# Looking up 13 embedding tables by one-hot matmul instead of 11 in a DLRM tower, with a new order of the steps behind them

## The chip, the cores and the metric

The kernel runs on one core of a Trainium2 chip. The metric is the device time in microseconds; lower is better. The engines are PE (TensorE, matmuls), DVE (VectorE), ACT (ScalarE), POOL (GpSimd, which here issues the gathers) and SP (SyncE, which issues the other transfers).

## The reference

A recommendation tower: for each of 512 samples, 26 embedding rows are looked up, all pairwise dot products of the 27 features (26 rows and the dense input) are formed, and three dense layers follow.

```python
e = jnp.stack([tbl_0[ids[:, 0]], ..., tbl_25[ids[:, 25]]], axis=1)   # 512 x 26 x 128
T = jnp.concatenate([r_dense[:, None, :], e], axis=1)                # 512 x 27 x 128
Z = jnp.einsum('bnd,bmd->bnm', T, T)
z = Z[:, iu0, iu1]                                                   # 351 pairs above the diagonal
h = jnp.concatenate([z, r_dense], axis=1)                            # 512 x 479
h = jnp.maximum(h @ W_top1 + b_top1, 0.0)                            # 512 x 512
h = jnp.maximum(h @ W_top2 + b_top2, 0.0)                            # 512 x 256
y = h @ W_top3                                                       # 512 x 1
```

All is float32. Six tables have 1000 rows, eleven have 1250, eight have 12500 and one 125000.

## The kernel before

**Two ways to look up a row.** Eleven small tables (`SELECTED`, the six of 1000 rows and five of 1250) are read whole into SBUF and selected by matmul. A table is laid out on 125 partitions with 8 or 10 rows on each; such a row position is called a place here (`PLACES`, `CHUNK0` counts them over the tables, 98 in all). For each place DVE builds a one-hot matrix of 125 x 512 (L516), and PE multiplies it by the table's high part (L629) and low part (L631), adding up in a bank of `sums`. ACT makes the high part by a cast (L417, step `load_in`), DVE the low part by a subtraction (L508), and ACT copies the sum to `featT` (L449). For the last selected table only samples 0 to 255 are done in this stage; its other half, `select_late`, comes in two parts later (L640). The other 15 tables (`GATHERED`) are gathered: for each of four tiles of 128 samples and each such table POOL issues one indirect DMA of 128 rows into `rows` (L387), 60 in all. The buffers of `rows` are two tiles deep.

**Row groups.** Gathered rows must be transposed. Step `rows` takes a group of up to four tables of one tile (L652 on PE), and ACT copies it to `featT` (L465). There are four groups to a tile, 16 in all, numbered 0 to 15; the fourth of each tile (3, 7, 11, 15) has three slots.

**Products and the layers.** Step `products` forms the pairwise products of 32 samples in 32 small matmuls into one of four `gram` banks (L674); P1[2] is the third of the four batches of tile 1. ACT and DVE each copy two quadrants of every batch out (L399). When a tile's four batches are out, DVE's `pack` transposes them (L562, L568) and DVE and ACT (`pack_act`) pack the narrow columns (L405). `pairsT` transposes a packed tile on PE (L702), ACT casts it to a high part (L481) and DVE subtracts the low part (L576). `dense` and `layer1` (L690, L714, L719) work on a pair of tiles, `layer2` (L736, L741) and `scores` (L749, L751) follow. The three loads of weights go through the same `load_in` as the tables (`weights_in` 0 to 2); the third is w2, which lands where one-hots stood.

**Order.** PE, DVE and ACT each walk the one list `SCHEDULE` and take their part of every step, strictly in that order; semaphores tie them. In the list the selection of table k is followed by a row group from k = 2 on, so nine groups stand among the eleven selections; the rest is written out by hand. SP loads table n once the low part of table n - 3 is made. POOL issues gather after gather, and each waits for a number of finished places:

```python
def behind_pe(gather):
    return min(12 * gather // 5 - 12, CHUNK0[-1])
```

DVE clears the unused slots of `featT` behind its last one-hot (L543); the first products wait for it.

Of the kernel before, what the change touches and what calls it, by code (L numbers as in the profile page):

```python
# [16 lines left out]


SELECT_PARTS = 125
SELECTED_COUNT = 11  # L20
SELECTED = sorted((f for f in range(TABLES) if ROWS[f] <= 1250), key=lambda f: ROWS[f])[:SELECTED_COUNT]
GATHERED = [f for f in range(TABLES) if f not in SELECTED]
PLACES = [ROWS[f] // SELECT_PARTS for f in SELECTED]
MAX_PLACES = max(PLACES)
CHUNK0 = [sum(PLACES[:k]) for k in range(SELECTED_COUNT + 1)]
ROW0_AT = {n: at for at, n in enumerate(sorted(set(PLACES)))}
# [61 lines left out]
WEIGHT_COLS = CHUNKS1 * HIDDEN1 // 2  # L88
LOADS = SELECTED_COUNT + WEIGHT_LOADS

# [18 lines left out]
def raw_landed_at(n):  # L109

    return sum(32 if m < SELECTED_COUNT else 16 for m in range(n % RAW_BUFFERS, n + 1, RAW_BUFFERS))

# [10 lines left out]
def schedule():  # L123

    order = [("keep_warm", WARM_UP_PRODUCTS[0])] + [("spread_ids", k) for k in range(SPREAD_FIRST)]
    order.append(("keep_warm", WARM_UP_PRODUCTS[1]))  # L130
    for k in range(SELECTED_COUNT):
        if k == 4:
            order.append(("dense_high", 0))
        order += [("select", k), ("rows", 1 if k >= ROWS_BEHIND else 0)]

    P0, P1, P2, P3 = ([("products", BATCHES * t + n) for n in range(BATCHES)] for t in range(TILES))
    row = ("rows", 1)
    order += [
        ("weights_in", 0), ("dense_low", 0),
        ("select_late", 0), P0[0], row, ("weights_in", 1),  # L140
        ("select_late", 1), P0[1], P0[2], row,
        P0[3], ("pack", 0), P1[0], P1[1], row,
        ("pack_act", 0), ("weights_in", 2), P1[2],
        P1[3], ("pack", 1), ("pairsT", 0), ("dense", 0), row,
        P2[0], ("pack_act", 1), P2[1], ("pairsT", 1),
        P2[2], row, ("layer1", 0),
        P2[3], ("pack", 2), row, ("dense", 1), row,
        P3[0], ("pack_act", 2), P3[1], ("pairsT", 2),
        P3[2], P3[3], ("pack", 3), ("pack_act", 3), ("layer2", 0),
        ("pairsT", 3), ("scores", 0), ("layer1", 1), ("layer2", 1), ("scores", 1),  # L150
    ]
    group = 0
    for step, n in order:
        if step == "rows":
            for group in range(group, group + n):
                yield step, group
            group += n > 0
        else:
            yield step, n


SCHEDULE = list(schedule())
assert [n for step, n in SCHEDULE if step == "rows"] == list(range(GROUPS * TILES))


def build(nc, idx, ids_by_table, dense_t, tables, w1, w2, b2, w3, out):
# [3 lines left out]
    with ExitStack() as ctx:  # L170
        def sb(name, shape, dt=fp32):
            return ctx.enter_context(nc.sbuf_tensor(name, shape, dt))
# [19 lines left out]
        products = sb("products", [P, 2, MOVING, SLOTS])  # L192
        ids_16 = sb("ids_16", [SELECTED_COUNT, B], mybir.dt.int16)
        ids_16_stored = nc.dram_tensor("ids_16_stored", (SELECTED_COUNT, B), mybir.dt.int16).ap()
# [601 lines left out]
```

## Time and profile before

| | us |
|---|---|
| three runs: median | 115.38 |
| three runs: lowest, highest | 113.27, 115.77 |
| the profiled execution | 116.56 |
| its span, first to last instruction | 113.7 |
| busy: PE / DVE / ACT / POOL | 101.1 / 81.4 / 69.7 / 68.4 |

The profile shows one execution. Its span is shorter than its device time by what lies around the instructions. Busy times are shares of different stages: the selection of tables, then the products with the first layer, then the end of the layers. So the instructions are read in order of time as well. The number in square brackets behind an instruction is the idle time of its engine just before it, with what ended that.

### The profile page before, as it was taken

The numbers are of one execution on the slowest core, as the hardware profiler recorded it, in microseconds if no ns is written. First come the engines' busy times: TensorE is split into PE (matmuls) and PEld (weight loads), VectorE is DVE, ScalarE is ACT, GpSimd is POOL, SyncE is SP. The second block draws the span as 40 slices with busy tenths as digits, with TensorE's granted clock in tenths as the row PEclk, the third lists the DMA queues.
The fourth block names the chain that finished last, engine by engine and source line by source line (L and its number), as shares of the span: only waits on it lengthen the run. The fifth ranks groups of instructions, "written<-read, shape, count | busy, mean of one in ns | idle before, by whom it ended". The sixth has DMA issues, their size and how long they took to land.

```text
span 113.7 us, 2576 instructions
## 1 busy us (share of the span) xinstructions
PE 101.1 (89%) x965; PEld 84.7 (74%) x965; DVE 81.4 (72%) x202; ACT 69.7 (61%) x130; POOL 68.4 (60%) x67
## 2 busy tenths in 40 slices
PE   4989896999969997999999949997699967999992
PEld 4837674778757885888899739996599956988970
DVE  4579969899699999999876835859932565871230
ACT  5268543989998577834468923897562558551411
POOL 2778778777787777877777776777777100000000
PEclk9999999999999999999999985999769999999999
DMA  2996999999999999646311111221112100000000
GB/s 67 284 248 130 254 255 251 260 223 206 218 184 229 185 216 230 196 161 200 77 52 46 50 48 46 59 62 50 48 49 66 32 0 0 6 0 0 0 0 0
DMA packets 6243, 13.33 MB, mean 117 GB/s; under 512 B 2212, under 2 KB 3374, under 8 KB 6232
## 3 DMA queue, kind: packets, MB, share of 16 engines
q1 hardware_dynamic: 4168, 9.20, 34.3%
q0 software_dynamic: 1920, 3.94, 14.1%
q8 instruction: 7, 0.11, 0.4%
q10 hardware_dynamic: 144, 0.05, 0.2%
q14 instruction: 4, 0.03, 0.1%
HBM read 13.17 MB, written 0.01 MB: 116 GB/s over the span
## 4 chain that ended last, share of the span: by engine, by line
PE 47%; DMA 23%; ACT 8%; issue 7%; DVE 6%; SPq 5%; POOL 3%; POOLq 0%; DVEq 0%
DMA rows<-tbl,idx_sb 11%; PE gram L674 10%; PE sums L629 8%; DMA raw<-tbl 7%; PE sums L631 7%; PE sums L714 5%; DMA ids_stored<-ids 4%; PE rowsT L652 4%; POOL rows L387 3%; PE sums L719 3%; ACT table_h L417 2%; PE rowsT L736 2%; ACT featT L465 2%; SPq L350 2%; PE mlpT L736 2%
## 5 line engine op out<-in xcount | busy, mean ns | idle before, releaser
L387 POOL DMA_INDIRECT rows<-tbl,idx_sb x60 | 67.6, 1127 | 19.3 <-issue 11.3
L629 PE MATMUL sums<-onehot,table_h 125*128 125x512 f32 (+1 forms) x96 | 37.4, 394 | 2.8 <-DVE onehot L516 2.3
L516 DVE TENSOR_SCALAR onehot<-ids_rel 125x512 fp32r<-125x512 f32 x98 | 35.1, 429 | 1.3 <-ACT ids_rel L430 1.3
L631 PE MATMUL sums<-onehot,table_l 125*128 125x512 f32 (+1 forms) x96 | 36.1, 380 | 0.0
L629 PEld LDWEIGHTS sums<-onehot,table_h 125*128 125x128 f32 x96 | 18.0, 188 | 8.8 <-DVE onehot L516 4.3
L631 PEld LDWEIGHTS sums<-onehot,table_l 125*128 125x128 f32 x96 | 18.1, 188 | 3.0
L674 PE MATMUL gram<-featT 128*64 128x52 f32 x512 | 19.2, 239 | 0.9 <-ACT featT L465 0.9
L674 PEld LDWEIGHTS gram<-featT 128*64 128x64 f32 x512 | 18.0, 154 | 2.3 <-ACT featT L465 1.1
L465 ACT COPY featT<-rowsT 128x512 f32<-128x512 f32 (+1 forms) x16 | 16.9, 1059 | 3.7 <-PE rowsT L652 3.6
L417 ACT CAST table_h<-raw 125x1024 fp32r<-125x1024 f32 (+2 forms) x11 | 12.4, 1130 | 8.3 <-DMA raw<-tbl 8.3
L508 DVE TENSOR_TENSOR table_l<-raw,table_h 125x1024 fp32r<-125x1024 f32 (+2 forms) x11 | 14.5, 1315 | 3.4 <-ACT table_h L417 3.4
L399 DVE COPY products<-gram 32x208 f32<-32x208 f32 x32 | 12.0, 376 | 5.7 <-PE gram L674 5.0
L449 ACT COPY featT<-sums 128x512 f32<-128x512 f32 (+1 forms) x11 | 11.7, 1061 | 7.1 <-PE sums L631 7.1
L399 ACT COPY products<-gram 32x208 f32<-32x208 f32 x32 | 10.4, 324 | 6.9 <-PE gram L674 6.6
L652 PE MATMUL rowsT<-identity,rows 128*128 128x128 f32 x60 | 10.7, 291 | 2.6 <-DMA rows<-tbl,idx_sb 2.6
L652 PEld LDWEIGHTS rowsT<-identity,rows 128*128 128x128 f32 x60 | 7.4, 145 | 4.9 <-DMA rows<-tbl,idx_sb 3.3
L582 DVE SCALAR_TENSOR_TENSOR onehot<-sums,onehot 128x512 fp32r<-128x512 f32 x4 | 2.8, 692 | 9.1 <-ACT onehot L487 9.1
L714 PE MATMUL sums<-pairs_h,w_h 128*128 128x256 f32 x24 | 6.4, 302 | 0.0
L487 ACT ACTIVATE onehot<-sums 128x512 fp32r<-128x512 f32 x4 | 2.4, 598 | 6.4 <-PE sums L719 6.4
L430 ACT ACTIVATE ids_rel<-ids_all,minus_row 125x512 f32<-125x512 int16 x8 | 5.7, 716 | 0.9 <-DMA ids_all<-ids_stored 0.9
L714 PE MATMUL sums<-pairs_h,w_l 128*128 128x256 f32 x24 | 6.1, 288 | 0.0
L714 PEld LDWEIGHTS sums<-pairs_h,w_h 128*128 128x128 f32 x24 | 4.9, 202 | 0.4 <-ACT pairs_h L481 0.4
(71 smaller groups left out, 99.1 us busy)
## 6 DMA issues: line engine op xcount, KB each, us to landing
raw<-tbl SPq DMA_DIRECT2D x5, 560.0 KB
raw<-tbl SPq DMA_DIRECT2D x5, 448.0 KB
raw<-w SPq DMA_DIRECT2D x3, 512.0 KB
ids_all<-ids_stored SPq DMA_DIRECT2D x8, 128.0 KB, 9.5
rows<-tbl,idx_sb POOLq DMA_INDIRECT x60, 3.7
raw<-tbl SPq DMA_DIRECT2D x1, 336.0 KB
raw<-tbl SPq DMA_DIRECT2D x5, 65.0 KB
raw<-tbl SPq DMA_DIRECT2D x5, 52.0 KB
```

Of the source, the lines that this page charges most:

```text
L387: pool.indirect_dma_start(rows[:, t % 2, s, :], None, tables[f], bass.IndirectOffsetOnAxis(ap=idx_sb[:, t, f:f + 1], axis=0)).then_inc(row ...
L399: last = copy(products[rows_of_b, t % 2, :, BATCH * batch:BATCH * (batch + 1)], src)
L417: nc.scalar.copy(high, raw[0:parts, n % RAW_BUFFERS, first:cols]).then_inc(load_high, 1)
L449: nc.scalar.copy(slot_view(SELECT_SLOT0 + n, samples), by_sample(sums[:, n % 2, samples])).then_inc(selected_copied, 1)
L465: nc.scalar.copy(dst.rearrange("p g b f -> p f b g"), rowsT[:, 0:len(slots), :].rearrange("p f (b g) -> p f b g", b=FOUR)).then_inc(rows_c ...
L508: nc.vector.tensor_tensor(low, raw[0:parts, n % RAW_BUFFERS, first:cols], high.bitcast(fp32), ALU.subtract).then_inc(load_low, 1)
L516: nc.vector.tensor_scalar(onehot[0:SELECT_PARTS, n % ONEHOTS, :], ids_rel[0:SELECT_PARTS, k % IDS_BUFFERS, :], float(c), None, ALU.is_equa ...
L629: nc.tensor.matmul(dst, table_h[0:SELECT_PARTS, n % PART_BUFFERS, c, :], hot, start=(c == 0), stop=False)
L631: nc.tensor.matmul(dst, table_l[0:SELECT_PARTS, n % PART_BUFFERS, c, :], hot, start=False, stop=(c == PLACES[n] - 1)).then_inc(chunk_selec ...
L652: last = nc.tensor.transpose(rowsT[:, i, :], rows[:, t % 2, s, :], identity[:])
L674: last = nc.tensor.matmul(dst.rearrange("p (b j) -> p b j", b=TWO), two.rearrange("p b s -> p (b s)"), two[:, :, 1:FEATURES], start=True, ...
L714: nc.tensor.matmul(layer1_block(u), w[:, c, P * u:P * (u + 1)], pairs_h[:, c, :], start=False, stop=False)
```

## The change

Two more tables of 1250 rows are selected by matmul: 13 tables with 118 places, where 11 had 98. The gathered tables are then 13, and POOL issues 52 gathers. There are still four row groups to a tile, 16 in all; the fourth of each has one slot. Eleven groups stand among the selections, and five behind them, where seven stood. The list behind the selections is rewritten: the row groups stand elsewhere, and `pairsT 0`, `dense 0` and `dense 1` stand in other places among the products.

```diff
--- before.py
+++ after.py
@@ -17,7 +17,7 @@
 
 
 SELECT_PARTS = 125
-SELECTED_COUNT = 11
+SELECTED_COUNT = 13
 SELECTED = sorted((f for f in range(TABLES) if ROWS[f] <= 1250), key=lambda f: ROWS[f])[:SELECTED_COUNT]
 GATHERED = [f for f in range(TABLES) if f not in SELECTED]
 PLACES = [ROWS[f] // SELECT_PARTS for f in SELECTED]
@@ -138,14 +138,14 @@
     order += [
         ("weights_in", 0), ("dense_low", 0),
         ("select_late", 0), P0[0], row, ("weights_in", 1),
-        ("select_late", 1), P0[1], P0[2], row,
-        P0[3], ("pack", 0), P1[0], P1[1], row,
-        ("pack_act", 0), ("weights_in", 2), P1[2],
-        P1[3], ("pack", 1), ("pairsT", 0), ("dense", 0), row,
-        P2[0], ("pack_act", 1), P2[1], ("pairsT", 1),
-        P2[2], row, ("layer1", 0),
-        P2[3], ("pack", 2), row, ("dense", 1), row,
-        P3[0], ("pack_act", 2), P3[1], ("pairsT", 2),
+        ("select_late", 1), P0[1], row,
+        P0[2], P0[3], ("pack", 0), P1[0], row,
+        P1[1], ("pack_act", 0), ("weights_in", 2), P1[2], ("pairsT", 0), row,
+        P1[3], ("pack", 1),
+        P2[0], ("pack_act", 1), P2[1], ("dense", 0), ("pairsT", 1), row,
+        P2[2], ("layer1", 0),
+        P2[3], ("pack", 2),
+        P3[0], ("pack_act", 2), P3[1], ("dense", 1), ("pairsT", 2),
         P3[2], P3[3], ("pack", 3), ("pack_act", 3), ("layer2", 0),
         ("pairsT", 3), ("scores", 0), ("layer1", 1), ("layer2", 1), ("scores", 1),
     ]
```

On DVE, in the tables of ten places, the piece of the difference (`table_l` is a table's low part, `onehot` ten one-hots):

```order
 L516 TENSOR_SCALAR onehot<-ids_rel 125x512 x9
+L508 TENSOR_TENSOR table_l<-raw,table_h 125x1280
+L516 TENSOR_SCALAR onehot<-ids_rel 125x512 x10
+L508 TENSOR_TENSOR table_l<-raw,table_h 125x1280
+L516 TENSOR_SCALAR onehot<-ids_rel 125x512 x10
 L508 TENSOR_TENSOR table_l<-raw,table_h 125x1280
```

Two subtractions and 20 one-hots are added there.

On PE, behind the last part of the late selection, before (a batch of products is x16 here and x32 in the trace, which counts each of these float32 matmuls twice; L652 turns row groups, L702 the packed pairs of a tile):

```order
L674 MATMUL gram<-featT 64x52 x32
L652 MATMUL rowsT<-identity,rows 128x128 x4
L674 MATMUL gram<-featT 64x52 x48
L652 MATMUL rowsT<-identity,rows 128x128 x3
L674 MATMUL gram<-featT 64x52 x32
L702 MATMUL mlpT<-identity,packed 128x128 x3
L690 MATMUL sums<-dense_h,w_h 128x256
```

And the same place with the change:

```order
L674 MATMUL gram<-featT 64x52 x16
L652 MATMUL rowsT<-identity,rows 128x128 x4
L674 MATMUL gram<-featT 64x52 x48
L652 MATMUL rowsT<-identity,rows 128x128 x4
L674 MATMUL gram<-featT 64x52 x32
L702 MATMUL mlpT<-identity,packed 128x128 x3
L652 MATMUL rowsT<-identity,rows 128x128 x4
L674 MATMUL gram<-featT 64x52 x48
L690 MATMUL sums<-dense_h,w_h 128x256
```

The pair transposes of tile 0 now stand behind P1[2], a row group comes right behind them, and the dense part waits three batches more.

On DVE, between the third load of weights (`onehot<-raw,onehot`) and the pack of tile 1 (L562), the piece of the difference:

```order
 L508 TENSOR_TENSOR onehot<-raw,onehot 128x1024
-L399 COPY products<-gram 32x26x8 x4
+L399 COPY products<-gram 32x26x8 x2
+L576 TENSOR_TENSOR pairs_l<-mlpT,pairs_h 128x3x128
+L399 COPY products<-gram 32x26x8 x2
 L562 STREAM_TRANSPOSE packed<-products 128x352
 L568 STREAM_TRANSPOSE narrow<-products 128x480
```

The low part of the pairs of tile 0 now stands ahead of that pack; it stood behind it.

## Rows read from the trace of the kernel before

**Rows 1.** The page: span, and the TensorE clock in 40 slices

```profile
span 113.7 us, 2576 instructions
...
PEclk9999999999999999999999985999769999999999
```

**Rows 2.** Busy time of the engines in one stretch, clock, DMA share, GB/s

```profile
30.00:40.00 10.00, 9.13 (x44) 7.13 (x43) 9.61 (x22) 8.05 (x10) 8.17 (x7) 1.00 1.05 200
```

**Rows 3.** PE by time: start us, us, line, operation, count, [idle before]

```profile
44.17 0.49 PE L652 MATMUL rowsT<-identity,rows 128*128 128x128 f32 x3
45.58 0.33 PE L652 MATMUL rowsT<-identity,rows 128*128 128x128 f32 x1 [0.92 <-DMA rows<-tbl,idx_sb]
...
50.34 0.60 PE L652 MATMUL rowsT<-identity,rows 128*128 128x128 f32 x4
...
55.33 0.49 PE L652 MATMUL rowsT<-identity,rows 128*128 128x128 f32 x3
...
58.05 0.60 PE L652 MATMUL rowsT<-identity,rows 128*128 128x128 f32 x4
```

**Rows 4.** DVE in order of time, last tables

```profile
44.66 1.48 DVE L508 TENSOR_TENSOR table_l<-raw,table_h 125x1280 fp32r<-125x1280 f32 x1
...
49.52 1.48 DVE L508 TENSOR_TENSOR table_l<-raw,table_h 125x1280 fp32r<-125x1280 f32 x1
50.92 5.33 DVE L516 TENSOR_SCALAR onehot<-ids_rel 125x512 fp32r<-125x512 f32 x15
56.74 2.19 DVE L543 MEMSET featT<- 128x2560 f32 x1 [0.49 <-issue]
```

**Rows 5.** POOL in order of time, the gathers

```profile
30.59 2.11 POOL L387 DMA_INDIRECT rows<-tbl,idx_sb  x1 [0.30 <-issue]
...
35.80 1.43 POOL L387 DMA_INDIRECT rows<-tbl,idx_sb  x1 [0.30 <-PE sums L631]
...
56.31 0.95 POOL L387 DMA_INDIRECT rows<-tbl,idx_sb  x1 [0.30 <-PE sums L631]
...
87.55 0.94 POOL L387 DMA_INDIRECT rows<-tbl,idx_sb  x1 [0.30 <-issue]
```

**Rows 6.** The chain of waits, 60 to 70 us: start us, us, what

```profile
64.29 2.88 DMA rows<-tbl,idx_sb
```

**Rows 7.** PE in order of time, second stage

```profile
66.69 0.33 PE L652 MATMUL rowsT<-identity,rows 128*128 128x128 f32 x1 [1.52 <-DMA rows<-tbl,idx_sb]
...
67.47 4.56 PE L674 MATMUL gram<-featT 128*64 128x52 f32 x96
...
72.44 2.08 PE L674 MATMUL gram<-featT 128*64 128x52 f32 x64
...
98.33 0.74 PE L736 MATMUL rowsT<-onehot 128*128 128x256 f32 x4
```

**Rows 8.** The chain of waits, 72 to 92 us

```profile
73.39 0.77 ACT packed L405 x7
...
75.21 1.23 DVE onehot L508
...
78.14 0.06 DVE packed L562
...
80.04 0.57 DVE pairs_l L576
...
80.75 0.52 PE mlpT L702 x3
81.27 1.88 PE gram L674 x32
...
84.20 1.66 PE sums L714 x12
...
88.73 1.07 PE gram L674 x32
```

**Rows 9.** Groups by line: count, busy us, mean ns, idle

```profile
L399 DVE COPY products<-gram 32x208 f32<-32x208 f32 x32 | 12.0, 376 | 5.7 <-PE gram L674 5.0
```

## The prediction

> **What bounds the kernel now.** I read the page first for the span and the granted clock [rows 1], then PE, DVE and POOL in order of time, because the busy shares mix two stages. In the first, up to the transposes that start at 58.05, PE multiplies one-hots by tables; one whole 10-place table with its group of row transposes takes it 55.33 - 50.34 = 4.99 us [rows 3]. DVE needs 49.52 - 44.66 = 4.86 us for the same table (one subtraction, ten one-hots) and stands without a pause from one to the next [rows 4]. PE and DVE are thus level, and the DMA engines were busy all the time between 30 and 40 us [rows 2].
>
> In the second stage (58.05 to 98.33, that is to the first instruction of layer 2), PE has 40.3 us, and much of it is waiting. It waits 1.52 us for a gathered row at 66.69 [rows 7]; POOL issues its gathers without a pause until 87.55 [rows 5], so the rows come at POOL's pace. It also waits at 80.75 for the packed pairs of tile 1 [rows 8]. After both the clock fell to the lower of its two levels: 96 products after the first took 4.56 us, where 64 took 2.08 a little later [rows 7]; 32 after the second took 1.88, and 1.07 at the upper level [rows 8]. The page's clock line shows both places, at its 24th and 25th and its 29th and 30th slice [rows 1]. The third stage, from 98.33 to 113.7, is 15.4 us in which the change touches nothing.
>
> **The sum, first stage.** Two tables of 10 places are added, the eleventh becomes a whole one and the last is again halved: 2 x 4.99 = 10.0 us on PE. Off it go two things. Group 5 of the row transposes waited for its last gather; PE resumed at 45.58 although its other three transposes began at 44.17 [rows 3]. The four would have been through 0.36 us after 44.17, so about 1.15 us went. With 13 gathers to a tile that group ends at gather 20 instead of 22, two gathers of 1.58 us earlier (below), so I drop that wait. And each tile's fourth group has one slot instead of three, which takes 0.25 us off. The last transposes of the stage start at 58.05 + 10.0 - 1.15 - 0.25 = 66.6. Does DVE permit it? Its last run of 15 one-hots starts at 50.92 + 2 x 4.86 = 60.6 and, with the 5.33 us it takes, ends at 66.0 [rows 4]; the last matmul pair of the stage can follow then. That cover is only 0.6 us deep: were PE any faster, DVE would set the time. The clearing of the padding, 2.19 us after a gap of 0.49 [rows 4], ends at 68.7, and the first products wait for it. They were not held by it before. ACT's added work (two casts, two copies out of PSUM, two id conversions) fits in its idle time.
>
> **The sum, POOL.** Eight gathers of 60 go. While DVE builds one-hots, 13 gathers took 56.31 - 35.80 = 20.5 us, 1.58 each; from 56.31 to 87.55 it was 24 in 31.2, 1.30 each [rows 5]. Now the one-hots last to 66.0, so gathers 36 to 41 go at the slower pace and gather 42 starts at 67.1. At 1.30 gather 46 starts at 72.3, gather 50 at 77.5, the last, 51, at 78.8, against 87.55. A row landed 2.88 us after such a start [rows 6]: gather 50 lands at 80.4. The limit that ties gathers to finished places (`behind_pe`) asks 110 of 118 places for the last and never binds.
>
> **The sum, second stage.** PE's prices: one batch of 32 products 1.04 (half of 2.08 [rows 7]), four row transposes 0.36 and one 0.1, half of the late selection 1.2, dense part 1.45, pair transposes 0.36, layer 1 of a pair 4.3 (84.20 to 88.73 [rows 8], less 0.2 for its slow start). From 66.6: row transposes to 67.0, late half to 68.2, wait for the padding to 68.7, P0[0] to 69.8, one row and the other late half to 71.1, P0[1], a group, P0[2], P0[3], P1[0] to 75.8 (group 13, whose gather 46 lands at 75.2, is just in time), that group, P1[1], P1[2] to 78.3. Next stands pairsT 0, which needs ACT's part of the packing. ACT comes through seven copies of products pairs, a late copy, row copies and the second weight cast and reaches the packing at 78.1; it takes 0.77 [rows 8]. So PE waits 0.65 us and turns the pairs by 79.3. Then group 14, whose last gather lands at 80.4: a wait of 1.2 us, transposes to 80.9. P1[3], P2[0], P2[1] and dense 0 fill to 85.5.
>
> The pairs of tile 1 are the next hinge. DVE, behind it, has the subtraction of the third weights, copies at 0.77 a batch (2 x 376 ns [rows 9]), and a pack of 80.04 - 78.14 = 1.9 us [rows 8]. ACT's cast of those weights starts at 78.9, DVE's subtraction ends at 81.1, P1[2], the low half of pairs 0, P1[3] and the pack follow: 85.1. That is 0.4 us ahead of PE. pairsT 1, one row, P2[2], layer 1, P2[3], P3[0], P3[1], dense 1, pairsT 2, P3[2], P3[3] are 12.85 us without a wait that I can find: layer 2 starts at 98.35, where it was 98.33. The second stage is 8.5 us shorter and starts 8.6 later. **The change gives back on POOL's side what it costs PE**, because before it PE had idle time there, and now has 0.5 + 0.65 + 1.2.
>
> **The clock.** The two waits of 0.65 and 1.2 us stand 0.36 us of work apart. Two waits before it were answered by the lower clock (1.52 and the 1.9 ahead of 80.75), one of 0.92 was not [rows 1, 3, 7, 8]. Priced from the first, the fall costs 4.56 - 3.12 = 1.4 us; priced at nothing it is 0. My pair of waits lies between the rows, so I take half, 0.7. The span becomes 113.7 + 0.7 = 114.4. The profiled execution took 116.56 with a span of 113.7, 2.86 outside it, and is 1.18 above the median of 115.38; so I add 1.7 to a span: **116.1 us**.
>
> **A rule weighed.** Gathers beside DVE's work are longer in the rows: the one at 30.59 took 2.11 us and began 0.2 us into a table's subtraction; in the stretch with one-hots the mean pace is 1.58, after it 1.30 [rows 5]. The Trainium skill (SBUF — State Buffer, "Who interferes with whom") says that tensor_scalar in a two-port mode locks GpSimd out for the whole instruction and that tensor_tensor takes only the pair's read side. On its figure for a DMA held in this way (620 ns become 3100, section "A bandwidth-pool intuition that's wrong") each gather beside the added one-hots would cost an estimated 2.5 us more, and the six of them 15 us. The rows show 0.28 more per gather, over both kinds of instruction.
>
> **Rivals.** (a) *The packing of tile 1 comes late* (slower). Its place is the 0.4 us margin at 85.1. It decides once ACT or DVE is more than 0.4 us behind my walk, and each takes its work strictly in order, so any wait moves all behind it. For it: before, PE waited there for exactly this chain, ACT's weight cast, DVE's subtraction at 75.21, four copies and the pack [rows 8]. Against: the weights now stand one batch further ahead of that pack. If it repeats the wait of 1.9 and the lower clock after it (1.7: products and row transposes took 84.20 - 81.27 = 2.9 us where 1.4 would do, and layer 1 began 0.2 slow), less the 0.7 already counted and 0.4 of margin, it adds 2.5: span 116.9, time 118.6. Chance 0.22.
>
> (b) *The added tables' gathers come much later* (slower). All six gathers beside the added one-hots take the longest price of the rows, 2.11 + 0.30 = 2.4 instead of 1.58: the rows of group 14 land 4.9 us later and PE, which waits there already, all of it too; on 113.7, without the clock's part: span 118.6, time 120.3. The same place catches a saturated DMA: the engines were at 1.05 between 30 and 40 [rows 2], and two more tables prolong that stretch. Against it speaks that 13 gathers in a row averaged 1.58. The Trainium skill's lock, above, is the rule that would bring it. Chance 0.08.
>
> (c) *POOL runs ahead, and PE alone sets the time* (faster). If the gathers beside the one-hots go at 1.30, gather 50 lands 1.7 us earlier, the 1.2 us wait is gone and the clock stays: 113.7 - 1.2 = 112.5. If ACT's packing and the padding are also on time, 111.3; PE has nothing else to give. I take 111.6, time 113.3. For it: fewer row copies for ACT, and DVE and the transfers no longer compete late. Against: the measured pace. Chance 0.25, of which 0.2 is beyond 2%.
>
> (d) That the change does not do what it says can be left out: the orders show the added tables and the removed gathers.
>
> **How the numbers follow.** The forecast has 0.45, span 113.4 to 115.8. Two per cent (2.3 us) is about what can be told from no change here, since the three runs before lie 113.27 to 115.77. Faster takes 0.2 of (c); slower takes 0.19 of (a), (b)'s 0.08 and 0.02 of the forecast's upper tail: 0.29; the rest, 0.51, is the same. The likeliest case alone is 115.1 to 117.5; the range reaches to (c) and (a): 112.3 to 119.3.
>
> **What the next profile will show.** If right: the last transposes before the late selection near 66.6; POOL's last gather near 78.8; a PE wait of about 1 us for DMA at the group after the first pair transposes; layer 2 first near 98.4; the span about 114. A wait of PE on the pairs of tile 1 near 85.5 means (a); gathers later than 80 mean (b); no DMA wait after 66 us means (c). I would be wrong outright if the tables' steady step came out well above 4.99, which then adds twice to everything.

## The result, and the profile after

The changed kernel took 116.15 us (median of 13 runs, 115.46 to 116.68), the kernel before 115.2 (13 runs, 112.91 to 115.99). The ratio is 1.0205, with a 95% interval of 1.0158 to 1.0254: about 2% slower. About half of the executions of the kernel before, the profiled one among them, had a mean granted clock of 0.97 and took some 2 us more than those at 1.00; the ratio leaves them out, which puts the kernel before at about 113.8 us and the cost of the change at 2.3, and no execution of the changed kernel was like that. The profiled execution of the changed kernel took 116.5 us with a span of 114.7.

The page of the changed kernel, its span and PE's line:

```profile
span 114.7 us, 2670 instructions
...
PE 105.6 (92%) x997; PEld 88.0 (77%) x997; DVE 91.1 (79%) x224; ACT 72.8 (63%) x136; POOL 62.8 (55%) x59
```

The page has no line of the granted clock, as there was in [rows 1]: the mean granted clock was 1.00.

PE in order of time: two row groups one whole table apart, the last group before the late selection, and the first products.

```profile
44.47 0.60 PE L652 MATMUL rowsT<-identity,rows 128*128 128x128 f32 x4
...
49.50 0.60 PE L652 MATMUL rowsT<-identity,rows 128*128 128x128 f32 x4
...
66.98 0.60 PE L652 MATMUL rowsT<-identity,rows 128*128 128x128 f32 x4
...
69.13 1.14 PE L674 MATMUL gram<-featT 128*64 128x52 f32 x32 [0.35 <-ACT featT L465]
```

A table takes 49.50 - 44.47 = 5.03 us, as before (4.99, [rows 3]); group 5, at 44.47, does not wait. The last transposes of the stage start at 66.98, where 58.05 stood.

DVE in order of time, its last tables and the padding [rows 4]:

```profile
54.65 1.48 DVE L508 TENSOR_TENSOR table_l<-raw,table_h 125x1280 fp32r<-125x1280 f32 x1
...
59.52 1.48 DVE L508 TENSOR_TENSOR table_l<-raw,table_h 125x1280 fp32r<-125x1280 f32 x1
60.92 5.33 DVE L516 TENSOR_SCALAR onehot<-ids_rel 125x512 fp32r<-125x512 f32 x15
66.72 2.19 DVE L543 MEMSET featT<- 128x2560 f32 x1 [0.48 <-issue]
```

59.52 - 54.65 = 4.87 us a table, without a pause; the one-hots end at 66.2 and the clearing at 68.9. The first products start 0.2 us later.

POOL in order of time, the gathers [rows 5]:

```profile
36.05 1.44 POOL L387 DMA_INDIRECT rows<-tbl,idx_sb  x1 [0.30 <-PE sums L631]
...
60.05 1.77 POOL L387 DMA_INDIRECT rows<-tbl,idx_sb  x1 [0.30 <-PE rowsT L652]
...
66.30 0.94 POOL L387 DMA_INDIRECT rows<-tbl,idx_sb  x1 [0.30 <-PE sums L631]
...
79.63 0.94 POOL L387 DMA_INDIRECT rows<-tbl,idx_sb  x1 [0.30 <-issue]
```

Gathers 22 to 41 took 66.30 - 36.05 = 30.25 us, 1.59 each, the last ten 1.33 each, and the last begins at 79.63 instead of 87.55.

PE in the second stage: the pair transposes of tile 0, group 14, three batches, the pair transposes of tile 1, and layer 2 [rows 7, 8]:

```profile
79.59 0.52 PE L702 MATMUL mlpT<-identity,packed 128*128 128x128 f32 x3 [0.68 <-issue]
79.95 0.49 PE L652 MATMUL rowsT<-identity,rows 128*128 128x128 f32 x3
80.86 0.33 PE L652 MATMUL rowsT<-identity,rows 128*128 128x128 f32 x1 [0.42 <-DMA rows<-tbl,idx_sb]
81.11 3.01 PE L674 MATMUL gram<-featT 128*64 128x52 f32 x96
...
86.08 0.52 PE L702 MATMUL mlpT<-identity,packed 128*128 128x128 f32 x3 [0.35 <-DVE packed L405]
...
99.04 0.73 PE L736 MATMUL rowsT<-onehot 128*128 128x256 f32 x4
```

Three waits stand there: 0.68 for ACT's packing (the trace puts it down to issue; ACT's last packing copy ends when it does), 0.42 for a gathered row, 0.35 for DVE's pack. The 96 products at 81.11 took 3.01 us, at the upper level of the clock, where 96 took 4.56 in [rows 7]. From 66.98 to 99.04 are 32.1 us; 40.3 were before, two falls of the clock among them [rows 1].

### The profile page after: what moved, and what is told of

The parts are those of the page before. It is cut to its first block, busy times and chain, and to the rows that moved or that the text cites. A ratio compares the mean times of both kernels' runs of the same rounds, so it can differ in the third digit from the quotient of the medians.

```text
span 114.7 us, 2670 instructions
## 1 busy us (share of the span) xinstructions
PE 105.6 (92%) x997; PEld 88.0 (77%) x997; DVE 91.1 (79%) x224; ACT 72.8 (63%) x136; POOL 62.8 (55%) x59
## 4 chain that ended last, share of the span: by engine, by line
PE 67%; DMA 10%; ACT 8%; DVE 6%; issue 4%; SPq 3%; DVEq 0%
PE sums L629 17%; PE sums L631 16%; PE gram L674 10%; PE sums L714 5%; DMA raw<-tbl 5%; DMA ids_stored<-ids 5%; PE rowsT L652 4%; PE sums L719 3%; PE sums L640 2%; ACT table_h L417 2%; ACT featT L465 2%; PE rowsT L736 2%; PE mlpT L736 2%; PE sums L690 1%; DVE products L399 1%
## 5 line engine op out<-in xcount | busy, mean ns | idle before, releaser
L387 POOL DMA_INDIRECT rows<-tbl,idx_sb x52 | 62.0, 1192 | 17.0 <-PE sums L631 8.8
L629 PE MATMUL sums<-onehot,table_h 125*128 125x512 f32 (+1 forms) x116 | 45.4, 395 | 3.4 <-DVE onehot L516 3.1
L631 PE MATMUL sums<-onehot,table_l 125*128 125x512 f32 (+1 forms) x116 | 43.8, 381 | 0.0
L516 DVE TENSOR_SCALAR onehot<-ids_rel 125x512 fp32r<-125x512 f32 x118 | 42.2, 427 | 1.3 <-ACT ids_rel L430 1.3
L629 PEld LDWEIGHTS sums<-onehot,table_h 125*128 125x128 f32 x116 | 21.8, 188 | 10.6 <-DVE onehot L516 3.9
L631 PEld LDWEIGHTS sums<-onehot,table_l 125*128 125x128 f32 x116 | 21.8, 188 | 3.7
L508 DVE TENSOR_TENSOR table_l<-raw,table_h 125x1280 fp32r<-125x1280 f32 (+2 forms) x13 | 17.5, 1343 | 3.5 <-ACT table_h L417 3.5
L417 ACT CAST table_h<-raw 125x1280 fp32r<-125x1280 f32 (+2 forms) x13 | 15.0, 1150 | 7.0 <-DMA raw<-tbl 6.9
L674 PE MATMUL gram<-featT 128*64 128x52 f32 x512 | 16.6, 222 | 0.3 <-ACT featT L465 0.3
L652 PE MATMUL rowsT<-identity,rows 128*128 128x128 f32 x52 | 8.7, 276 | 0.4 <-DMA rows<-tbl,idx_sb 0.4
L652 PEld LDWEIGHTS rowsT<-identity,rows 128*128 128x128 f32 x52 | 6.4, 140 | 1.9 <-DMA rows<-tbl,idx_sb 0.7
L405 ACT COPY packed<-narrow 128x2 f32<-128x2 f32 (+6 forms) x28 | 3.2, 193 | 3.6 <-DVE narrow L568 3.6
```

Of the source, the lines that this page charges most:

```text
L387: pool.indirect_dma_start(rows[:, t % 2, s, :], None, tables[f], bass.IndirectOffsetOnAxis(ap=idx_sb[:, t, f:f + 1], axis=0)).then_inc(row ...
L417: nc.scalar.copy(high, raw[0:parts, n % RAW_BUFFERS, first:cols]).then_inc(load_high, 1)
L508: nc.vector.tensor_tensor(low, raw[0:parts, n % RAW_BUFFERS, first:cols], high.bitcast(fp32), ALU.subtract).then_inc(load_low, 1)
L516: nc.vector.tensor_scalar(onehot[0:SELECT_PARTS, n % ONEHOTS, :], ids_rel[0:SELECT_PARTS, k % IDS_BUFFERS, :], float(c), None, ALU.is_equa ...
L629: nc.tensor.matmul(dst, table_h[0:SELECT_PARTS, n % PART_BUFFERS, c, :], hot, start=(c == 0), stop=False)
L631: nc.tensor.matmul(dst, table_l[0:SELECT_PARTS, n % PART_BUFFERS, c, :], hot, start=False, stop=(c == PLACES[n] - 1)).then_inc(chunk_selec ...
```

## The experiments

All are told with their ratio to the kernel before (interval in brackets). "Stage" is the time in microseconds from the last row transposes before the late selection to the first instruction of layer 2, from the profile of each. A profile shows one execution, and one fall of the clock in it makes the stage some 1.5 us longer (shown below), so small differences of stages are weak evidence beside the ratios.

**Who gave PE the 8.2 us back.** First, both kernels without the gathers of tiles 2 and 3 (samples 256 to 511 get the rows of tiles 0 and 1):

```diff
                 for s, f in enumerate(GATHERED):
+                    if t >= 2:
+                        continue
...
-                        pe.wait_ge(rows_landed[s], 16 * (t + 1))
+                        pe.wait_ge(rows_landed[s], 16 * min(t + 1, 2))
```

> The kernel before, 11 tables, without the 30 gathers of tiles 2 and 3 (those tiles use the rows of tiles 0 and 1 again; the part left out is the lookup of the gathered tables for samples 256 to 511). Theory (POOL's pace holds the second stage of the kernel before): PE's work there is some 30 of its 40.3 us, so without the waits for gathers the span falls from 113.7 to about 105, the time to 106 to 108, ratio 0.92 to 0.94. Rival (PE, ACT and DVE hold each other in both kernels, and it is the new order of the steps that gives back what the two tables cost): under 1 us of gain, ratio above 0.99.

Measured: 110.8 us, ratio 0.971 [0.964, 0.979]. These gathers are worth 2.9% or 3.3 us, not 8 or 9. Both expectations missed. PE in order of time, in this kernel:

```profile
57.32 0.60 PE L654 MATMUL rowsT<-identity,rows 128*128 128x128 f32 x4
...
76.47 0.52 PE L704 MATMUL mlpT<-identity,packed 128*128 128x128 f32 x3 [1.91 <-DVE pairs_l L578]
76.92 1.88 PE L676 MATMUL gram<-featT 128*64 128x52 f32 x32
...
94.07 0.74 PE L738 MATMUL rowsT<-onehot 128*128 128x256 f32 x4
```

With no gather to wait for, PE still waits 1.91 us at 76.47 for DVE's pack of tile 1, the clock falls after it (32 products in 1.88 us), and the stage is 94.07 - 57.32 = 36.75 us long.

> The changed kernel, 13 tables, without the 26 gathers of tiles 2 and 3 (the same part left out). Theory: only the 0.42 us wait for the last row of group 14 goes, and some of the lengthening of ACT's chain; span 113.5 to 114.4, time about 115.5, ratio to the kernel before 1.00 to 1.02. If POOL still held it, more than 1.5 us would go. The difference to the same edit of the kernel before is the bare price of two tables: 8.5 to 10 us.

Measured: 115.6 us, ratio 1.014 [1.008, 1.020], stage 31.65. As the theory said: POOL no longer holds the changed kernel. The bare difference of the two kernels is 4.8 us, where 8.5 to 10 were expected, so something other than gathers gives back the rest. The wait of 0.42 us for a gather is gone here, and the one at the pack of tile 1 has grown from 0.35 to 1.04:

```profile
85.59 0.52 PE L704 MATMUL mlpT<-identity,packed 128*128 128x128 f32 x3 [1.04 <-DVE packed L407]
```

So behind the changed kernel's wait for a gather stands the pack of tile 1, as it does in the kernel before.

**Is it the order?** 13 tables in the old order, and 11 in the new one:

```diff
-SELECTED_COUNT = 11
+SELECTED_COUNT = 13
...
-        ("select_late", 0), P0[0], row, ("weights_in", 1),
-        ("select_late", 1), P0[1], P0[2], row,
+        ("select_late", 0), P0[0], ("weights_in", 1),
+        ("select_late", 1), P0[1], P0[2],
```

> 13 tables, but the steps behind them in the order of the kernel before (its first two row groups dropped, since they stand among the selections now). Theory (the count of tables makes the time, the order is worth little): within 1.5 us of the changed kernel, time 115.5 to 117.5. Rival (the order gives back the 8.5 us): well above, 118 or more.

Measured: 119.21 us, ratio 1.046 [1.040, 1.051], stage 35.2. The theory fell: at 13 tables the order is worth 2.5% or 2.9 us (3.1 in the stage). PE in this kernel:

```profile
84.92 0.78 PE L702 MATMUL mlpT<-identity,packed 128*128 128x128 f32 x3 [2.21 <-DVE pairs_l L576]
85.63 1.96 PE L674 MATMUL gram<-featT 128*64 128x52 f32 x32
...
96.65 2.08 PE L674 MATMUL gram<-featT 128*64 128x52 f32 x64 [0.46 <-ACT featT L465]
99.41 0.52 PE L702 MATMUL mlpT<-identity,packed 128*128 128x128 f32 x3 [0.68 <-issue]
...
101.86 0.74 PE L736 MATMUL rowsT<-onehot 128*128 128x256 f32 x4
```

and DVE, up to the pack of tile 1 that PE waits for:

```profile
79.39 1.23 DVE L508 TENSOR_TENSOR onehot<-raw,onehot 128x1024 fp32r<-128x1024 f32 x1
80.64 1.56 DVE L399 COPY products<-gram 32x208 f32<-32x208 f32 x4
82.31 0.55 DVE L562 STREAM_TRANSPOSE packed<-products 128x352 f32<-128x352 f32 x1
```

PE waits 2.21 us, the clock falls (1.96 for 32 products), and later it waits 0.46 for the copy of a row group that stands just ahead of tile 3's products, and 0.68 at the next pair transposes. In the changed kernel the last two row groups stand right behind the pair transposes of tiles 0 and 1, and none is left for the end.

```diff
-SELECTED_COUNT = 13
+SELECTED_COUNT = 11
...
-        P2[2], ("layer1", 0),
-        P2[3], ("pack", 2),
+        P2[2], row, ("layer1", 0),
+        P2[3], ("pack", 2), row,
```

> 11 tables with the changed order (two row groups added, one behind P2[2], one behind the pack of tile 2). Theory: the gathers come at POOL's pace whatever the order, so the time stays that of the kernel before within 1 us, 113 to 116, with the TensorE clock below 1 in some runs. Rival (the order gives back what the tables cost): faster than the kernel before by 2 us or more.

Measured: 116.45 us, ratio 1.020 [1.014, 1.027], stage 42.4. The theory of no effect and its rival both missed: the order alone makes 11 tables slower, by as much as the whole change. PE in this kernel:

```profile
66.27 0.33 PE L652 MATMUL rowsT<-identity,rows 128*128 128x128 f32 x1 [1.70 <-DMA rows<-tbl,idx_sb]
...
76.58 0.33 PE L652 MATMUL rowsT<-identity,rows 128*128 128x128 f32 x1 [0.73 <-DMA rows<-tbl,idx_sb]
...
85.25 0.33 PE L652 MATMUL rowsT<-identity,rows 128*128 128x128 f32 x1 [1.21 <-DMA rows<-tbl,idx_sb]
...
93.08 2.08 PE L674 MATMUL gram<-featT 128*64 128x52 f32 x64 [1.10 <-ACT featT L465]
...
99.04 0.74 PE L736 MATMUL rowsT<-onehot 128*128 128x256 f32 x4
```

Row groups that stand early in the list wait for their gathers: 1.70, 0.73 and 1.21 us in these rows, 5.1 us in all where the kernel before waits 1.7, and 1.10 for ACT's copy of the last. With 11 tables the new order costs 2.0%, with 13 it gains 2.5%: which order is right depends on the number of gathers. Put the other way, two more tables cost 4.6% in the old order and nothing in the new one, and still the whole is 2% slower than before.

**The chain to the pack of tile 1.** The third weights (w2) are needed by layer 2 alone; their cast on ACT and subtraction on DVE stand ahead of that pack. Moved, in both kernels:

```diff
-        ("pack_act", 0), ("weights_in", 2), P1[2],
+        ("pack_act", 0), P1[2],
...
-        P2[2], row, ("layer1", 0),
+        P2[2], row, ("weights_in", 2), ("layer1", 0),
```

> The kernel before, with the third load of weights (w2, needed by layer 2 alone) taken in just ahead of layer 1 instead of behind the packing of tile 0. Theory (beside POOL's pace, the second stage was held by ACT and DVE work queued ahead of the pack of tile 1): PE's wait of 1.9 us at the pair transposes of tile 1 shrinks to under 0.5 and the clock doesn't fall there; time 112.0 to 113.5, ratio 0.975 to 0.99. Rival (the gathers hold that stretch anyway and take back what is won): ratio above 0.995.

Measured: 113.5 us, ratio 0.9975 [0.992, 1.003], no difference. The wait at the pair transposes of tile 1 in the kernel before, and then PE in this kernel:

```profile
80.75 0.52 PE L702 MATMUL mlpT<-identity,packed 128*128 128x128 f32 x3 [1.90 <-DVE pairs_l L576]
```

```profile
66.77 0.33 PE L652 MATMUL rowsT<-identity,rows 128*128 128x128 f32 x1 [1.23 <-DMA rows<-tbl,idx_sb]
...
79.52 0.52 PE L702 MATMUL mlpT<-identity,packed 128*128 128x128 f32 x3 [0.68 <-issue]
79.97 1.14 PE L674 MATMUL gram<-featT 128*64 128x52 f32 x32
...
89.96 0.57 PE L652 MATMUL rowsT<-identity,rows 128*128 128x128 f32 x2 [0.62 <-DMA rows<-tbl,idx_sb]
...
96.63 0.74 PE L736 MATMUL rowsT<-onehot 128*128 128x256 f32 x4
```

The wait shrank from 1.9 to 0.68 us and the clock stayed up (32 products in 1.14), and then the last row group waited 0.62 us for a gather that before was there in time. All waits for gathers in this stage add up to 3.1 us, where they were 1.7. Both theories have a part: the place was a wait of its own, and the gathers took it back.

> The changed kernel with the same step moved to the same place, ahead of layer 1. Theory: DVE's pack of tile 1 ends 2 us earlier, so PE's wait of 0.35 us there goes, and no more, since PE has little else to wait for: ratio to the changed kernel 0.990 to 1.000, time 115.3 to 116.1. If more than 1 us goes, DVE and not PE held the changed kernel.

Measured: 115.76 us, ratio 1.017 [1.008, 1.025]; against 1.0205 of the changed kernel this can't be told apart, as expected. In the profile the wait of 0.35 at the pack is gone, the one for a gather has grown from 0.42 to 0.59, and the stage is 31.7. With the gathers taken away the pack's wait grew, with the pack early the gather's grew; no run took both away at once.

Dense 0 moved alone, with 13 tables in the old order:

```diff
-        P1[3], ("pack", 1), ("pairsT", 0), ("dense", 0), row,
-        P2[0], ("pack_act", 1), P2[1], ("pairsT", 1),
+        P1[3], ("pack", 1), ("pairsT", 0), row,
+        P2[0], ("pack_act", 1), P2[1], ("dense", 0), ("pairsT", 1),
```

> 13 tables in the old order, with one step moved as the change moves it: dense 0 stands behind P2[1], just ahead of the pair transposes of tile 1. Theory (what the new order is worth comes from having PE's independent work where PE waits for the pack of tile 1): the wait of 2.2 us there shrinks to about 0.8 and the clock doesn't fall: 1.4 us for the work and some 1.5 for the clock, time 116.3 to 117.8 against 119.2. Rival (DVE's chain up to that pack sets the time, and work moved on PE changes nothing): the pack starts at the same time, but so does everything behind it, 118.7 or more.

Measured: 117.53 us, ratio 1.040 [1.028, 1.052], stage 33.7.

```profile
84.95 0.52 PE L702 MATMUL mlpT<-identity,packed 128*128 128x128 f32 x3 [2.04 <-DVE pairs_l L576]
85.40 1.14 PE L674 MATMUL gram<-featT 128*64 128x52 f32 x32
...
100.38 0.74 PE L736 MATMUL rowsT<-onehot 128*128 128x256 f32 x4
```

The time is the theory's and the mechanism the rival's. The pair transposes start at 84.95, where they started at 84.92: DVE's chain sets that moment, whatever PE does ahead of it, and PE still waits 2.04 us. The stage is 1.5 us shorter, and all of it comes behind that place: the clock did not fall this time. All four executions of the kernel with the old order had a mean granted clock of 0.985, three of four here had 1.00. By the ratios the gain is only 0.6%, and their intervals overlap; so the 1.5 us is what the two traces show, and not what the times prove.

**12 tables.**

First in the new order, against the changed kernel:

```diff
-SELECTED_COUNT = 13
+SELECTED_COUNT = 12
...
-        P2[2], ("layer1", 0),
+        P2[2], row, ("layer1", 0),
```

> 12 tables in the changed order, with a row group added behind P2[2]. Theory (more tables shift work from POOL to PE, 4.99 us a table, and the best count is where both waits are small): the first stage ends near 62, the last gather is issued near 84, PE waits 1 to 2 us for gathers; time 113.0 to 115.5. Rival (each table costs PE its whole price, nothing of it given back): halfway between 11 and 13 tables in this order, 116.3.

Measured: 115.68 us, ratio 1.016 [1.008, 1.023], stage 36.1, between theory and rival. Its groups wait 3.0 us for gathers, 0.91, 0.94 and 0.77 of it at single places. Then in the old order, against the kernel before:

```diff
-SELECTED_COUNT = 11
+SELECTED_COUNT = 12
...
-        ("select_late", 0), P0[0], row, ("weights_in", 1),
+        ("select_late", 0), P0[0], ("weights_in", 1),
```

> 12 tables in the order of the kernel before, with its first row group dropped. Halfway between 11 (113.9) and 13 tables (119.2) in this order would be 116.5; that is what the theory that PE pays for each table and the pack of tile 1 stands late expects. The theory of POOL's pace alone expects no loss: 114 or less.

Measured: 114.36 us, ratio 0.996 [0.986, 1.005], stage 34.7. From 11 to 12 tables nothing is lost, from 12 to 13 some 5%. DVE at the third weights, and PE at the pair transposes of tile 1:

```profile
74.76 1.22 DVE L508 TENSOR_TENSOR onehot<-raw,onehot 128x1024 fp32r<-128x1024 f32 x1 [0.44 <-ACT onehot L417]
...
80.54 0.52 PE L702 MATMUL mlpT<-identity,packed 128*128 128x128 f32 x3 [2.02 <-DVE pairs_l L576]
80.99 1.14 PE L674 MATMUL gram<-featT 128*64 128x52 f32 x32
```

No PE wait for a gather is in its second stage; the 2.02 us for the pack of tile 1 are.

> 12 tables in the old order, with the third weights taken in just ahead of layer 1. Theory: the wait of 2.0 us at the pair transposes of tile 1 shrinks to 0.7 or less as it did with 11 tables (1.9 to 0.7), and here no gather takes it back, since none was waited for: time 112.0 to 113.2, ratio 0.975 to 0.99. Rival (it comes back at the next pack, whose row groups are late): ratio above 0.99.

Measured: 111.79 us (111.58 to 111.96), ratio 0.9885 [0.984, 0.993]. **This beats both kernels**: 12 tables, the old order, and the w2 step ahead of layer 1. How much of it is the w2 step can't be told from the ratios (0.9885, and 0.996 without it, with overlapping intervals); the stage is 1.35 us shorter. PE in it:

```profile
61.30 0.60 PE L652 MATMUL rowsT<-identity,rows 128*128 128x128 f32 x4
...
78.89 0.52 PE L702 MATMUL mlpT<-identity,packed 128*128 128x128 f32 x3 [0.68 <-ACT packed L405]
...
89.44 2.08 PE L674 MATMUL gram<-featT 128*64 128x52 f32 x64 [0.68 <-ACT featT L465]
...
94.65 0.74 PE L736 MATMUL rowsT<-onehot 128*128 128x256 f32 x4
```

The wait at the pack is 0.68 where it was 2.02, none is for a gather, and the stage is 33.35 us long. The time is a little better than expected, the ratio is inside the range.

> The kernel before this one with dense 0 moved behind P2[1] as well. Theory: PE's rest of a wait at that place is covered too, and the pack of tile 1 itself, 1.4 us earlier on PE's side, now meets DVE: another 0.3 to 0.8 us; time 111.5 to 112.8, ratio 0.97 to 0.985. Rival: no further gain, DVE's chain is then the bound.

Measured: 112.1 us, ratio 0.987 [0.978, 0.996]. The wait went and the time did not: no gain, as the rival said.

**The pacing of gathers.**

```diff
-                    if chunks > 0:
-                        pool.wait_ge(chunk_selected, chunks)
```

> The changed kernel without the rule that ties gathers to finished places. Theory (the rule never holds a gather past the first tables; POOL's 0.30 us ahead of each gather is its own issue time, though the trace puts it down to PE's matmuls): the last gather starts within 1 us of the 79.6 us of the changed kernel, time 115.5 to 116.7. Rival (the rule paces POOL, 8.8 us in all): last gather before 75, and PE's wait for gathers gone, or the table loads slowed by the gathers that come early.

Measured: 116.24 us, ratio 1.030 [1.013, 1.046], the last gather at 79.22: no difference to the changed kernel. The waits of the changed kernel list, as the second longest,

```profile
POOL rows L387 <- PE sums L631: 8.8, 29, 0.3
```

29 times 0.3 us. Without that wait the 0.30 stands before every gather all the same, so it is POOL's own.

## Why the prediction was right, and where its reasoning was not

The forecast was 116.1 us, the median 116.15; the span was to be 114.4 and was 114.7. As a time of the changed kernel this is right. As a change it is not: the sum said 0.7 us more than the profiled execution before, in which the clock fell twice [rows 1], and by the ratio the change costs 2.3 us. "Within 2%" had the largest chance for that reason, and the ratio came out just above it, at 1.0205. The last 0.05 us of the agreement are luck, as the parts show.

- *First stage.* 66.6 forecast, 66.98 measured. The price of a table (4.99, then 5.03), the vanished wait of group 5 and DVE's cover (one-hots from 60.92 against 60.6) held. That group 5 does not wait is less sure a gain than it looks: with 11 tables its wait was 0.92 us in the profile before and 0.60 with the w2 step moved, but none in that with the new order, whose first stage is the same program and ended at 56.68. 0.3 of the 0.4 us was there before 31 us: DVE's subtraction at 30.65 stood at 30.39 before.
- *POOL.* Last gather 78.8 forecast, 79.63 measured; 1.58 and 1.30 a gather, 1.59 and 1.33 measured. The 20 added one-hots did not slow the gathers further: rival (b) did not occur, and the 15 us weighed for six gathers are far from what came.
- *PE's waits.* Forecast 0.5 for the padding, 0.65 for ACT's packing, 1.2 for group 14. Measured 0.35, 0.68 and 0.42. PE came to group 14 some 0.65 us later than forecast, so that wait shrank and the group was through 0.2 us late, at 81.1.
- *The hinge of rival (a).* The margin of 0.4 us at the pack of tile 1 was not there: PE waited 0.35. DVE in this stretch, the third weights' subtraction, the pack and its last copies:

```profile
80.54 1.23 DVE L508 TENSOR_TENSOR onehot<-raw,onehot 128x1024 fp32r<-128x1024 f32 x1 [0.77 <-ACT onehot L417]
...
84.06 0.55 DVE L562 STREAM_TRANSPOSE packed<-products 128x352 f32<-128x352 f32 x1
...
85.26 0.67 DVE L405 COPY packed<-narrow 128x1 f32<-128x1 f32 x8
```

The subtraction ends at 81.8, where 81.1 was forecast, because ACT came to the cast at 79.4 and not at 78.9. The place was right, the wait was a fifth of the 1.9 us that this rival took, and the clock did not fall.
- *The clock.* This term was mis-sized: 0.7 us were added for half a fall, and none came. In its place stood 0.7 us of small delays; layer 2 began at 99.04, not at 98.35, and the remaining 0.3 us of the span stands behind it. So the total is nearer than its parts.
- *The reason given for the total.* The sentence that failed is "The change gives back on POOL's side what it costs PE". The walk through the new order came to 8.5 us less in the second stage, and 8.2 were measured, but the sentence named one cause for it, and before had two falls of the clock in those 8.2. The first stage is 8.9 us longer and by the ratio the whole change costs 2.3, so some 6.6 come back. 13 tables in the old order cost 4.6% or 5.2 us, so some 3.7 come back with the tables and 2.9 with the order. Taking away half the gathers, and with them every wait for one in the second stage, is worth 3.3 us to the kernel before and 0.7 to the changed one: POOL's share is at most half. The profiles say the same in stages: without gathers 40.3 becomes 36.75 (one fall of the clock instead of two is part of it), 13 tables in the old order have 35.2, and the new order 32.1; of the last 3.1 us, 1.5 are the fall of the clock that was not there once dense 0 had moved. That the step from 36.75 to 35.2 comes from fewer row groups and transposes is argued and not shown. This is also why taking gathers away helped the kernel before so little: behind its waits for gathers stood the pack of tile 1.

Two things stay open. In the old order the step from 12 to 13 tables costs some 5%: the second stage starts 5.1 us later (66.66 against 61.60) and is not shorter for it (35.2 against 34.7, a fall of the clock of some 1.5 us among the first). One reason is plain: with 12 tables PE waits for no gather in that stage any more, so the 13th has no such wait to give back. Why the fewer transposes and copies give so little is not. With 13 tables DVE has no pause from 69.31 to that pack, with 12 it pauses 0.26 us (at 69.99) and 0.44 (at 74.76); a full DVE would explain it, but no run took work off DVE at 13 tables in that order. And what makes the clock fall after one wait of 2 us and not after another was not found.

## What to carry to other kernels

When work is moved from one engine to another, ask not only what the relieved engine gives back, but which second wait stands right behind the first: take the suspected bound away (here, the gathers that PE waits for) before naming it as the reason. Read the zero too: a profile can show an execution in which the clock fell, here some 2 us worse than others of the same kernel, and a change judged from it looks cheap. An order written out by hand fits one balance; row groups that are better late with 60 gathers are better early with 52. Each half of the change alone was a loss, and so was the whole. Work that nobody needs yet, queued in order ahead of something that is waited for (the w2 load), is worth moving early: it gave nothing with 11 tables, and with 12 it is part of both kernels that beat the one before.

## What the runs showed of the hardware

- A wait of PE of about 2 us was followed by the lower clock in some profiles and not in others: after 1.91 and 2.21 us, 32 products took 1.88 and 1.96; after 2.04 and 2.02 in the two kernels next to these, 1.14. In this kernel the price of one fall is about 1.5 us (stages of 35.2 and 33.7 with the pair transposes at the same time), and the chance of it can't be read from one profile.
- A gather that begins while DVE subtracts one tensor in SBUF from another ends 0.80 to 0.83 us after the end of that subtraction, however long it has run: so do all 24 gathers in the two main traces that begin 0.13 to 0.94 us into one. The one at 60.05 above, 0.53 us into the subtraction from 59.52, took 1.77 us, the one at 30.59 in [rows 5] 2.11, and in the changed kernel

```profile
72.29 1.23 DVE L508 TENSOR_TENSOR w_l<-raw,w_h 128x1024 fp32r<-128x1024 f32 x1
...
73.23 1.11 POOL L387 DMA_INDIRECT rows<-tbl,idx_sb  x1 [0.30 <-issue]
```

  ends at 74.34, 0.82 us after 73.52. Among the tables of ten places every third gather begins in one; the others took 1.09 us, and 0.94 once DVE built no one-hots. A gather that began 0.32 us into a subtraction with one operand in PSUM (L576, at 82.23 in the kernel before) took 0.94. The Trainium skill (SBUF — State Buffer, "Who interferes with whom") says that a DVE instruction with two SBUF inputs contends with a GpSimd instruction that reads SBUF; a gather reads its indices there (`idx_sb`), and the traces agree. The same section infers that tensor_tensor does not hold descriptor generation up; for these gathers the measurement decides, they are held. It also says that tensor_scalar in a two-port mode locks GpSimd out for the whole instruction; beside the one-hots (429 ns each) a gather took 0.15 us more, and no trace shows in which mode they ran.
